# A shared expert's output is added behind the gathered rows of its tile, and ScalarE copies its turned products

## What was changed

The copies of the turned products go from VectorE to ScalarE in all 24 steps, each ahead of the tanh of the next step. In `combine`, VectorE now forms the gates of the next step, adds the gathered rows of the tile, and adds the shared product of that tile last (`shared_sum`); the statistics in block 0 and the store of the output in block 1 wait for that addition. The early steps keep their place in the routing, without the copy.

```diff
--- before.py
+++ after.py
@@ -387,7 +387,7 @@
             mixture(0)
             mixture(1)
             for i in range(NT):
-                sp.wait_ge(s["f1_yg_used"], MOES[1].K * (i + 1))
+                sp.wait_ge(s["f1_sh_x"], MOES[1].early + i + 1)
                 sp.dma_start(out[i * P:(i + 1) * P, :], xres[:, i, :]).then_inc(s["out_done"], 16)
             sp.wait_ge(s["out_done"], 16 * NT)
 
@@ -592,21 +592,23 @@
                 if n > (mo.total if late else mo.early):
                     return
                 q = lambda n: s[f"{mo.tag}_{n}"]
-                p_, o_ = n % 2, (n - 1) % 2
-                if n > 0 and not (n == mo.early and late):
-                    v.wait_ge(q("sh_zt"), n)
-                    v.tensor_copy(zT[o_][:, :, :], bank[2][:, 0:256].rearrange("p (c t) -> p c t", c=2)).then_inc(q("sh_ztr"), 1)
+                p_ = n % 2
                 if n < mo.total and not (n == mo.early and not late):
                     v.wait_ge(q("sh_th"), n + 1)
                     link(v.scalar_tensor_tensor(ga[p_][:, :], gth[p_][:, :], 1.0, bank[p_][:, 0:256], ALU.add, ALU.mult))
                     v.tensor_tensor(zb[p_][:, :], ga[p_][:, :], bank[p_][:, 256:512], ALU.mult).then_inc(q("sh_z"), 1)
-                if n > 0 and not (n == mo.early and late):
-                    i = (n - 1) % NT
-                    v.wait_ge(q("sh_o"), n)
-                    if n > NT:
-                        v.wait_ge(q("sh_x"), n - NT)
-                    v.scalar_tensor_tensor(xres[:, i, :], bank[3 + o_][:, :], halfg[:, 2 + m:3 + m], xres[:, i, :],
-                                           ALU.mult, ALU.add).then_inc(q("sh_x"), 1)
+                if n > 0 and not late:
+                    shared_sum(m, n)
+
+            def shared_sum(m, n):
+                mo = MOES[m]
+                q = lambda n: s[f"{mo.tag}_{n}"]
+                i = (n - 1) % NT
+                v.wait_ge(q("sh_o"), n)
+                if n > NT:
+                    v.wait_ge(q("sh_x"), n - NT)
+                v.scalar_tensor_tensor(xres[:, i, :], bank[3 + (n - 1) % 2][:, :], halfg[:, 2 + m:3 + m], xres[:, i, :],
+                                       ALU.mult, ALU.add).then_inc(q("sh_x"), 1)
 
 
             def route(m):
@@ -771,23 +773,22 @@
             def combine(m):
                 mo = MOES[m]
                 q = lambda n: s[f"{mo.tag}_{n}"]
-                late = mo.early < NT * mo.shared
-                if late:
-                    shared_step(m, mo.early, True)
-                for n in range(NT * mo.K):
-                    i, k = n // mo.K, n % mo.K
-                    if k == 0:
-                        if late:
-                            shared_step(m, mo.early + i + 1, True)
-                        v.wait_ge(q("sh_x"), NT * mo.shared - NT + i + 1)
-                    v.wait_ge(q(f"yg_in{n % NYG}"), 16 * (n // NYG + 1))
-                    if k > 0:
-                        v.wait_ge(q("yg_used"), n)
-                    ins = v.scalar_tensor_tensor(xres[:, i, :], yrow[n % NYG][:, :], wk[:, i, k:k + 1], xres[:, i, :],
-                                                 ALU.mult, ALU.add)
-                    ins.then_inc(q("yg_used"), 1)
-                    if m == 0 and k == mo.K - 1:
-                        v.wait_ge(q("yg_used"), n + 1)
+                shared_step(m, mo.early, True)
+                if mo.early > 0:
+                    v.wait_ge(q("sh_x"), mo.early)
+                for i in range(NT):
+                    shared_step(m, mo.early + i + 1, True)
+                    for k in range(mo.K):
+                        n = i * mo.K + k
+                        v.wait_ge(q(f"yg_in{n % NYG}"), 16 * (n // NYG + 1))
+                        if k > 0:
+                            v.wait_ge(q("yg_used"), n)
+                        v.scalar_tensor_tensor(xres[:, i, :], yrow[n % NYG][:, :], wk[:, i, k:k + 1], xres[:, i, :],
+                                               ALU.mult, ALU.add).then_inc(q("yg_used"), 1)
+                    v.wait_ge(q("yg_used"), n + 1)
+                    shared_sum(m, mo.early + i + 1)
+                    if m == 0:
+                        v.wait_ge(q("sh_x"), mo.early + i + 1)
                         tile_stats(i)
 
             def attention():
@@ -1000,12 +1001,20 @@
                 else:
                     c.wait_ge(s["exp_in"], 1)
                     c.activation(sc[:, :, :], sc2[:, :, :], ACT.Exp).then_inc(q("act_done"), 1)
+                def shared_turned(n):
+                    c.wait_ge(q("sh_zt"), n + 1)
+                    c.copy(zT[n % 2][:, :, :], bank[2][:, 0:256].rearrange("p (c t) -> p c t", c=2)).then_inc(q("sh_ztr"), 1)
+
                 def shared_gates(ns):
                     for n in ns:
+                        if n > ns[0]:
+                            shared_turned(n - 1)
                         c.wait_ge(q("sh_mm"), n + 1)
                         if n >= 2:
                             c.wait_ge(q("sh_z"), n - 1)
                         c.activation(gth[n % 2][:, :], bank[n % 2][:, 0:256], ACT.Tanh, scale=0.5).then_inc(q("sh_th"), 1)
+                    if len(ns) > 0:
+                        shared_turned(ns[-1])
 
                 shared_gates(range(mo.early))
```

## The program it belongs to

```python
# x: 1024 tokens of 512 numbers; block 0: 16 experts, top 4; block 1: 16 experts, top 2
x = x + tanh(g_ffn[0]) * moe0(layernorm(x))
...
x = x + tanh(g_ffn[1]) * moe1(layernorm(x))

# both mixtures: routed experts, and a shared expert that every token passes
out_e = (silu(x @ Wg[e].T) * (x @ Wu[e].T)) @ Wd[e].T     # for the chosen e, weighted and summed
shared = (silu(x @ Sg.T) * (x @ Su.T)) @ Sd.T             # inner width 256 in block 0, 512 in block 1
return sum_of_weighted(out_e) + shared
```

## Baseline

| | us |
|---|---|
| median of 3 runs (lowest, highest) | 1385.16 (1384.78, 1385.4) |
| profiled execution: its own time, its span | 1387.18, 1385.4 |
| busy: PE, DVE, ACT, POOL | 1111.1, 641.8, 374.5, 203.8 |
| combine of block 0: first shared addition starts, statistics of the last tile start | 940.82, 997.75 |
| combine of block 1: first and last late step | about 1336 to 1383 |
| one late step on TensorE at full clock: `sh_in`, `sh_out`, `sh_turn` | 3.44, 1.72, 0.22 |
| 128x256 copy of `zT` on VectorE (L598) | 0.42 |

### Its profile

The page is one execution under the profiler, slowest core; times in us unless marked ns, Lnnn a source line. Parts: engine busy times, 40 slices in busy tenths (PEclk is TensorE's granted clock), DMA queues, the critical chain, the costliest instruction groups (busy, mean ns, idle before and its releaser), DMA issues.

```text
span 1385.4 us, 35675 instructions
## 1 busy us (share of the span) xinstructions
PE 1111.1 (80%) x14151; PEld 733.5 (53%) x14152; DVE 641.8 (46%) x2224; ACT 374.5 (27%) x1198; POOL 203.8 (15%) x375
## 2 busy tenths in 40 slices
PE   3887777778787777862999999998477767897897
PEld 2576777777677777631444444443233333465653
DVE  5655555555545555356222222226768866421235
ACT  2322222222222222110222222220077830133320
POOL 0000000000000000000111111106422200022222
PEclk7755555555555555565999999999789989999998
DMA  7000000000000000113444562725300040187543
GB/s 204 15 3 3 3 3 3 3 3 3 3 4 3 3 3 3 48 61 120 176 136 136 182 215 88 284 103 153 89 1 0 0 153 23 60 260 247 184 129 115
DMA packets 38811, 111.68 MB, mean 81 GB/s; under 512 B 6485, under 2 KB 6869, under 8 KB 35990
## 3 DMA queue, kind: packets, MB, share of 16 engines
q1 hardware_dynamic: 17366, 56.29, 12.0%
q0 software_dynamic: 10080, 33.04, 8.2%
q10 hardware_dynamic: 11232, 20.45, 4.0%
HBM read 82.99 MB, written 26.77 MB: 79 GB/s over the span
## 4 chain that ended last, share of the span: by engine, by line
PE 53%; DVE 20%; issue 13%; ACT 7%; DMA 4%; SPq 1%; POOL 1%; POOLq 0%; DVEq 0%; ACTq 0%; PEld 0%; PEldq 0%
PE bank L1295 15%; PE bank L1158 9%; PE bank L1310 7%; PE bank L1179 4%; DMA work<-hid_d,tli 3%; PE bank L1229 2%; PE bank L1246 2%; PE bank L1282 2%; PE bank L1169 2%; DVE xres L786 2%; DVE encloc L506 2%; PE bank L1135 2%; ACT prob L977 2%; ACT pact L1051 2%; ACT tg L980 2%
## 5 line engine op out<-in xcount | busy, mean ns | idle before, releaser
L1295 PE MATMUL bank<-region,work 128*128 x624 | 235.5, 522 | 4.0 <-POOLq L890 4.0
L1295 PEld LDWEIGHTS bank<-region,work 128*128 128x128 f32 x624 | 116.2, 196 | 81.3 <-issue 73.6
L1158 PE MATMUL bank<-va,th 128*16 128x2 f32 x4096 | 126.4, 167 | 21.0 <-ACT th L975 21.0
L1158 PEld LDWEIGHTS bank<-va,th 128*16 128x16 f32 x4096 | 119.3, 103 | 39.5 <-ACT th L975 38.0
L748 DVE SCALAR_TENSOR_TENSOR ga<-gth,bank 128x256 f32<-128x256 f32 (+1 forms) x78 | 28.7, 368 | 238.6 <-ACT gth L1018 238.6
L894 POOL DMA_INDIRECT work<-hid_d,tli x78 | 74.1, 950 | 419.3 <-PE bank L1282 226.7
L1135 PE MATMUL bank<-al,region 128*128 128x16 f16 x2080 | 115.8, 175 | 19.8 <-DVE al L553 18.9
L1310 PE MATMUL bank<-region,zT 128*128 x250 | 121.1, 597 | 1.2 <-DVE zT L755 1.2
L1135 PEld LDWEIGHTS bank<-al,region 128*128 128x128 f16 x2080 | 105.5, 104 | 29.1 <-DVE al L553 27.3
L1137 PE MATMUL bank<-al,region 128*128 128x16 f16 x2080 | 106.7, 174 | 0.0
L1137 PEld LDWEIGHTS bank<-al,region 128*128 128x128 f16 x2080 | 102.2, 104 | 0.0
(11 more groups left out here) (244 smaller groups left out, 1618.3 us busy)
## 6 DMA issues: line engine op xcount, KB each, us to landing
y_d<-work ACTq DMA_DIRECT2D x78, 256.0 KB, 2.1
region<-in_w SPq DMA_DIRECT2D x16, 1024.0 KB, 5.3
region<-in_w SPq DMA_DIRECT2D x32, 512.0 KB, 5.3
hid_d<-hid SPq DMA_DIRECT2D x16, 256.0 KB, 3.9
region<-in_w SPq DMA_DIRECT2D x16, 256.0 KB, 4.8
region<-in_s SPq DMA_DIRECT2D x3, 1024.0 KB, 4.8
xres<-in_x SPq DMA_DIRECT2D x8, 256.0 KB, 4.1
region<-comb_d SPq DMA_DIRECT2D x2, 1024.0 KB, 10.5
```

Source lines behind the costliest of these rows:

```text
L1158: ins = t.matmul(EB[0:B, 2 * u:2 * u + 2], th[:, u * B:(u + 1) * B], va2[:, :], start=False, stop=(u == NU - 1))
L1295: ins = t.matmul(bank[2 + b.par][x * TG:(x + 1) * TG, 0:2 * I], xgT[b.par][:, c, x * TG:(x + 1) * TG], up[:, bass.ds(at[x], 1), c, :].rear ...
```

## Expected

The prediction took VectorE's round trip to TensorE to bound block 0's combine, with GpSimd perhaps next; gains of 13 + 3.8 + 3.5 = 20.3 us gave 1364.9 us, range 1360.5 to 1370.0.

## Measured

| | before | after |
|---|---|---|
| median (lowest, highest), us | 1385.28 (1384.78, 1389.56) | 1367.45 (1365.66, 1368.69) |
| profiled execution: its own time, its span, us | 1387.18, 1385.4 | 1367.19, 1365.4 |

The account below looks back on a forecast made before the run.

Parts of the forecast that it names:

- the sign: Whole kernel: the change makes it faster, chance 0.97; same 0.01, slower 0.02.
- The round trip between VectorE and TensorE limits a tile: Combine of block 0: copy, turned product's multiplication and addition follow one another; 7.23 us a tile, VectorE idle 1.29 us.
- TensorE's own 5.4 us: Combine of block 0, after the change: TensorE needs 3.44 + 1.72 + 0.22 us a tile, just below VectorE's 5.6.
- The copy goes to ScalarE and the rows fill the idle time: Combine of block 0: removing the 0.33 us copy and filling 1.29 us idle leaves VectorE about 5.6 us a tile.
- GpSimd may become the limit at 5.9 us a tile: Combine of block 0: two gathers at 1.71 us and two at 1.25 with gaps take 5.9 us a tile.
- 13 us for the combine of block 0: Combine of block 0: gain taken for the whole stage, covering first, middle and last tiles.
- 9 to 11 us for the middle tiles: Combine of block 0: gain of the six or seven middle tiles at 5.6 to 5.9 us each.
- 3.8 us at the end of block 1: Last tile of block 1: copy runs at once, one addition follows the product; VectorE's 3.19 us wait shrinks; gain about 3.8.
- 3.5 us in the routing of block 1: Routing of block 1: ScalarE copies at once, so VectorE's 3.09 us wait goes, with some copies; gain about 3.5 us.
- Nothing was forecast for the attention: Attention, between combine of block 0 and routing of block 1: the prediction's sum holds no term for it.

## Looking back

### Why the time and the sign came out as forecast, and several terms did not

The main cause of the gain: before the change VectorE copied the turned product of the shared expert only after the 3.3 us of gathered rows and the statistics of the tile before. TensorE sat idle 1.6 us a tile for that copy, and VectorE then sat idle 1.29 us for TensorE's product. That made 7.23 us a tile. The combine of block 0, timed from its first gate of the shared expert to the aggregation of the statistics, took 64.22 us; after the change it is 5.52 us a tile with no idle time on VectorE, and 48.76 us. With the copy left on VectorE and the additions in the old order, but the copy placed ahead of the rows, the same stretch took 50.85 us: 13.4 of the 15.5 us come from the place of one 0.42 us instruction in a queue.

- **Total, forecast 1364.9 us in a range of 1360.5 to 1370.0:** 1367.45 us were measured. The forecast gain was 20.3 us; the two profiled executions are 20.0 us apart and the medians 17.8. That the sum fits the profiled pair so well is partly luck. The combine of block 0 gave 2.5 us more than forecast and the end 0.3 us more; the routing gave 1.0 us less, and 2.1 us were lost where nothing was forecast (1.2 in the attention, 0.5 ahead of the combine of block 0, 0.4 in the experts of block 1).
- **The round trip between VectorE and TensorE limits a tile, and TensorE's own 5.4 us stay just below VectorE's 5.6:** right. VectorE measured 5.52 us.
- **The copy goes to ScalarE and the rows fill the idle time, both as needed parts:** the mechanism was right, but the parts are not additive. In the combine of block 0 the copies on ScalarE with the old order took 50.03 us, the new order with the copies on VectorE 53.29, both together 48.76, from 64.22. Each shortens the same wait.
- **GpSimd may become the limit at 5.9 us a tile:** did not happen. That sum carried over two slow gathers of 1.41 us a tile; after the change one was slow in most tiles, and GpSimd took 5.53 us with its gaps. VectorE shows no wait for a gather. GpSimd had no idle time left either, so how much faster VectorE could go before it waits is open.
- **13 us for the combine of block 0:** too small by 2.5 us. The forecast named 9 to 11 us for the middle tiles, about 1 for the first and 3 to 4 for the last, which add up to 13 to 16; it took the lowest, and 15.5 were measured. The middle tiles came out at 7.23 - 5.52 = 1.7 us each, where 5.6 to 5.9 us a tile had meant 1.3 to 1.6, and the first gave 0.8. The last tile lost its 3.87 us wait for the product. That product started after TensorE had idled 5.03 us, and its four matmuls took 3.78 us at a granted clock of 0.50, where after the change they took 1.98; so 1.8 us of the gain are the low clock that the idling had brought.
- **3.8 us at the end of block 1:** 4.1 measured, from the last gate to the end (9.60 to 5.47). With the change in block 0 alone this piece took 9.17 us, with the same instructions as before, so about 0.4 us of it is scatter.
- **3.5 us in the routing of block 1, as the 3.09 us wait goes:** 2.5 measured in the profiled pair (53.75 to 51.29). This term was over-sized. The forecast counted the wait that goes and not the one that takes its place. TensorE had idled 5 us during the long part of the routing, its next first product ran in part at the low clock (5.08 us instead of 3.6), and the next gate waited 3.19 us for it instead of 1.60. How much of the 2.5 us belongs to the copies is known only roughly. With the copies on ScalarE the stretch took 51.29 and 52.52 us in two kernels whose instructions there are the same. With the early copies on VectorE it took 53.75 before and 52.55, 52.72, 52.93 and 52.94 us in four other kernels. All seven take the same 20.5 us up to the end of the long part and the same 22.57 us from the shared addition of the next step on, so the differences lie in the one round between. Shortest against shortest and longest against longest, the copies are worth 1.2 to 1.3 us, an estimate from single executions; the rest goes with the granted clock of that round (for the six microseconds around it 0.55 before, 0.70 in two of the kernels with its instructions).
- **Nothing was forecast for the attention:** it took 1.2 us more (149.37 against 148.15). The four kernels that add the shared product last in block 0 took 149.29 to 149.40 us, the three that add it first 147.83 to 148.15. So it goes with the order of the additions. Its cause is open. TensorE was granted 0.50 instead of 0.74 from 5 to 10 us into the attention, and the first scores were 1.2 us late; but only 0.16 us of that is left at the last of the scores. The other 1.06 us are lost behind them, 0.46 of it in the last 16 us, where the granted clock was 0.50 instead of 0.77 from 135 to 140 us. What sets that was not tried.

### What to carry to other kernels

When an engine waits for a product, follow the product back to the small copy that feeds it, and look at what stands ahead of that copy in its engine's queue: moving a 0.4 us instruction ahead of 4 us of work that did not need it was worth nearly as much (50.85 us for the stretch) as moving it to another engine (50.03). Two remedies for one wait do not add up; count the wait once. And when a wait goes, ask what the engine that is now asked earlier has done before: here a TensorE that had idled 5 us took 5.08 us for a product that otherwise takes 3.6, and a wait came up one instruction on.

### What the runs showed of the hardware

- **The same instructions at another granted clock.** After the routing's long part, in which TensorE idled 4.95 us, the next eight matmuls took 5.08 us after the change and 6.30 us in the kernel with the copies on ScalarE and the additions in the old order, whose routing has the same instructions and the same idle time (4.96 us). The six-microsecond windows around them (columns: window, its length, busy time with counts of PE, PEld, DVE, ACT and POOL, granted clock, DMA share, GB/s), after and then that kernel:

```profile
1154.20:1160.20 6.00, 5.91 (x12) 2.87 (x13) 2.77 (x12) 0.69 (x2) 0.00 (x0) 0.72 0.38 131
```

```profile
1153.60:1159.60 6.00, 5.87 (x9) 2.78 (x10) 2.81 (x12) 0.37 (x1) 0.00 (x0) 0.50 0.37 131
```

  0.50 is 1.2 GHz all through, 0.72 a mixture of that and 2.4 GHz. It is worth 1.2 us on the path (51.29 against 52.52 us for the routing of block 1), half of that stretch's whole gain. The Trainium skill, in "TensorE: Matmul & The Clock Gate", section "What's actually happening", says that how many matmuls run at the low clock before it is released varies from run to run of one kernel; this case's traces fit that, with 5.08 and 6.30 us for the same eight, but they are of two kernels that differ elsewhere, and no run here profiles one kernel twice.
- **Gathers beside additions.** In the combine of block 0 a gather took GpSimd 0.95 us when VectorE was adding no rows, and mostly 1.00 to 1.41 us when it ran beside the rows' additions. The Trainium skill, in "GPSIMD Engine Reference", section "8. Key points", says that GpSimd shares its SBUF interfaces with VectorE and contends with instructions that have two SBUF inputs; the additions of the gathered rows have two. The traces agree in part: after the change, of two gathers that lay within one tile's additions (957.37 to 960.68) one took 1.01 and one 1.41 us; before, one from 973.28 to 974.23 took 0.95 us although VectorE added rows from 972.61 to 974.22. No run here separates this from the wait for a buffer that the additions free.
- **The copy itself** is a little shorter on ScalarE: 0.37 us against 0.42 on VectorE for 128x256 numbers out of PSUM.
